# Decoder layer: attention work of a batch planned as six streams, and negated maxima transposed by one matmul per query tile

**Profiler page.** One profiled execution on the slowest core, in us unless ns is written; L12 is line 12 of the kernel. 1 busy time (PEld: TensorE's weight loads), 2 busy tenths in 40 slices (PEclk: granted clock), 3 DMA queues, 4 the chain that ended last, 5 costly groups with the idle time before them and its releaser, 6 DMA issues.

```text
span 3901.7 us, 48840 instructions
## 1 busy us (share of the span) xinstructions
PE 3433.5 (88%) x19713; PEld 2422.0 (62%) x19713; DVE 2115.2 (54%) x3890; ACT 1329.5 (34%) x1854; POOL 739.7 (19%) x601
## 2 busy tenths in 40 slices
PE   4678988899997888889999788889999888789998
PEld 3555554478875455458887455547887644447887
DVE  4565456556654455755765446655566544444554
ACT  1123333433322333343332333343332243343332
POOL 0021210022222021012233120102222211002331
PEclk9788899999998799989999889999999888889999
DMA  2011110011112111101112211101111211101111
GB/s 64 0 38 39 45 37 25 28 48 50 54 54 66 34 49 45 29 17 60 55 47 63 62 38 35 49 20 39 55 52 45 71 51 49 49 20 52 62 60 44
DMA packets 126083, 175.79 MB, mean 45 GB/s; under 512 B 19908, under 2 KB 88662, under 8 KB 125846
## 3 DMA queue, kind: packets, MB, share of 16 engines
q1 hardware_dynamic: 125858, 172.67, 15.2%
HBM read 148.47 MB, written 24.15 MB: 44 GB/s over the span
## 4 chain that ended last, share of the span: by engine, by line
PE 73%; DVE 12%; ACT 3%; issue 3%; DMA 1%; POOL 1%; SPq 1%; DVEq 0%; ACTq 0%; POOLq 0%
PE PS L1234 18%; PE PS L1248 17%; PE PS L892 7%; DVE mx L1738 6%; PE PS L1154 5%; PE PS L1133 5%; PE PS L1101 3%; PE PS L1182 3%; PE PS L1170 2%; PE PS L1162 2%; PE PS L1012 1%; PE PS L974 1%; PE PS L998 1%; PE PS L1116 1%; ACT qs L1356 1%
## 5 line engine op out<-in xcount | busy, mean ns | idle before, releaser
L1248 PE MATMUL PS<-mid,w 128*128 128x512 f32 x3072 | 779.0, 390 | 0.0
L1399 ACT ACTIVATE mid_in<-PS,eb 128x512 f32<-128x512 f32 x512 | 353.5, 691 | 968.4 <-PE PS L1234 968.3
L1248 PEld LDWEIGHTS PS<-mid,w 128*128 128x128 f32 x3072 | 577.6, 188 | 120.8
L1368 ACT ACTIVATE pt<-PS 128x1024 f32<-128x1024 f32 (+4 forms) x512 | 422.6, 863 | 524.2 <-PE PS L1136 266.3
L1881 DVE CAST mid<-mid_in 128x512 fp32r<-128x512 f32 x512 | 229.3, 448 | 557.7 <-ACT mid_in L1399 557.1
L1738 DVE TENSOR_REDUCE mx<-PS 128x4 f32<-128x616 f32 (+5 forms) x480 | 445.5, 959 | 132.5 <-PE PS L1105 86.6
L1133 PE MATMUL PS<-qs,keys 99*128 99x512 bf16 (+4 forms) x1024 | 302.1, 384 | 139.1 <-DVE mx L1738 80.7
L1883 DVE TENSOR_TENSOR mid<-mid_in,mid 128x512 fp32r<-128x512 f32 x512 | 383.2, 748 | 17.6
L1101 PE MATMUL PS<-keys,qs 96*128 96x154 bf16 (+4 forms) x1280 | 267.3, 323 | 86.7 <-DVE mx L1738 37.7
L1999 POOL TENSOR_TENSOR w<-w_in,w 128x512 fp32r<-128x512 f32 x128 | 212.3, 1660 | 535.0 <-ACT w L1391 535.0
L1133 PEld LDWEIGHTS PS<-qs,keys 99*128 99x128 bf16 (+1 forms) x1024 | 100.7, 111 | 271.5 <-DVE mx L1738 124.1
(11 more groups left out here) (243 smaller groups left out, 5138.8 us busy)
## 6 DMA issues: line engine op xcount, KB each, us to landing
w_in<-in_L_ffn_e_w SPq DMA_DIRECT2D x128, 256.0 KB, 2.8
w1a_in<-in_L_ffn_e_w SPq DMA_DIRECT2D x64, 256.0 KB, 2.7
w1b_in<-in_L_ffn_e_w SPq DMA_DIRECT2D x64, 256.0 KB, 3.4
keys<-k_store SPq DMA_DIRECT2D x48, 192.0 KB, 3.3
raw<-w_store SPq DMA_DIRECT2D x32, 256.0 KB, 3.4
oT<-w_store SPq DMA_DIRECT2D x32, 256.0 KB, 3.5
xq_store<-parts SPq DMA_DIRECT2D x16, 384.0 KB, 2.8
qs<-xq_store SPq DMA_DIRECT2D x32, 192.0 KB, 3.4
```

The source lines that it names most:

```text
L1248: m = nc.tensor.matmul(pair(use)[:, k * BANK:(k + 1) * BANK], w2[:, f, a, k * P:(k + 1) * P], mid[:, n % (LAG + 1), bb, :], start=(f == 0 ...
L1368: nc.scalar.activation(pt[0:ksz, index % 4, :, a:QW], pair(use).rearrange("p (j k) -> p j k", j=2)[0:ksz, :, a:QW], ACT.Exp, scale=SCALE). ...
L1399: nc.scalar.activation(mid_in[:, n % (LAG + 1), BANK:], PS[:, 6 + n % 2, :], ACT.Gelu, bias=eb1[:, e, f:f + 1]).then_inc(gelu_made, 1)
```

**Starting point.**

- time, median of 3: 3903.82 us (3898.26 to 3908.14)
- the profiled execution: 3903.03 us, span 3901.7 us
- PE busy: 3433.5 us, 88% of the span, 19,713 matmuls
- PE weight loads: 2422.0 us, 62%
- DVE busy: 2115.2 us, 54%
- ACT busy: 1329.5 us, 34%
- POOL busy: 739.7 us, 19%
- chain that ended last: PE 73%, DVE 12%, ACT 3%, issue 3%
- mean granted clock of PE: 0.917

**Task.**

```python
x = x + _L0_attn_ref(_layernorm(x), ...)                    # recurrence
x = x + _L0_xattn_ref(_layernorm(x), ctx_1024, ctx_1024, ...)  # cross attention
x = x + _L0_ffn_ref(_layernorm(x), ...)                     # self attention + mixture

def _L0_xattn_ref(q, k, v, Wq, bq, Wk, bk, Wv, bv, Wo, bo):
    logits = jnp.einsum('bhqd,bhkd->bhqk', qh, kh) * scale
    weights = jax.nn.softmax(logits, axis=-1)
    attn = jnp.einsum('bhqk,bhkd->bhqd', weights, vh)
    ...
def _block_fwd(x, ...):
    scores = jnp.einsum('bhqd,bhkd->bhqk', q, k) / hd ** 0.5
    scores = jnp.where(causal, scores, -jnp.inf)
    attn = jax.nn.softmax(scores, axis=-1)
    o = jnp.einsum('bhqk,bhkd->bhqd', attn, v)...
    a = o @ Wo + bo + x
    ...
    moe = jnp.einsum('bse,bsed->bsd', w, eo)
    return moe + a
```

**Patch.** The slots go. Six streams cover all units of a batch: reads of queries and keys, first passes, rows of maxima, second passes, ends, and the preparation of the later layers. At each step the planner takes the first stream, in a fixed order with the two passes last, that its model clock says is ready; a first pass that is over 1.25 units ahead of the second passes gives way to them. What a stream needs of another is asked afresh at each step.

The negated maxima were turned by one matmul per query tile and head, with a stationary block of 3 columns: 16 per unit, in two PSUM uses, each evicted by one 3x1024 copy on ACT. Now `neg` has 32 columns per head (3 used, the others zero from a memset at the start), one matmul per query tile turns all four heads (4 per unit, one PSUM use), and ACT lays the rows down by four 3x512 copies from partitions 0, 32, 64 and 96. `neg` is one buffer where it was two: unit u's waits for the matmuls of unit u-1. The tables of the model clock are changed along.

```diff
...
-SCAN_LENGTH, ATTENTION_LENGTH, MIXTURE_LENGTH, SHARE = 235.0, 677.0, 306.0, 0.6
-HOP, EARLY, FETCHED, PACE = 0.15, 0.3, 4.0, 1.0
+SCAN_LENGTH, ATTENTION_LENGTH, MIXTURE_LENGTH, SHARE = 235.0, 683.0, 300.0, 0.6
+HOP, EARLY, FETCHED, STORED, LEAD, NEVER = 0.15, 0.3, 4.0, 3.2, 1.25, 1e9
...
+def asked(ready):
+    return ready() if callable(ready) else ready
...
     def max_rows(self, b, s, n):
-        yield 0, self.rows_ready[b, s, n]
-        for j0 in range(0, HG, 2):
-            self.rows_ready[b, s, n] = self.through("act", "neg_rows", b, s, n, j0)
-        yield 1, self.room()
+        self.rows_ready[b, s, n] = self.through("act", "neg_rows", b, s, n)
...
-    def ahead(self, s, n):
...
-    def slot(self, b, u, other=None, amount=0.0):
...
+    def after_done(self, b, *needs):
+        return lambda: 0.0 if all(self.done[b, of] >= n for of, n in needs) else NEVER
+    def reads(self, b):
+        units_free = {2 * UNITS - 4: 10, 2 * UNITS - 3: 12, 2 * UNITS - 2: 13, 2 * UNITS - 1: 14}
+        for u, (s, n) in enumerate(self.units):
+            free = max(u - 2, units_free.get(u, 0), UNITS if s == SELF and 2 <= n < G else 0)
+            sources = [(b, s, 1, n // G)] + [(b, s, 0, n // G)] * (s == SELF)
+            yield 0.0, lambda: 0.0 if (self.done[b, "second"] >= free
+                                       and all(key in self.stored for key in sources)) else NEVER
+            stored = max(self.stored[key] for key in sources)
+            if s == SELF:
                 self.add("fetch", b, s, n)
...
-    def start(self, b):
...
+            self.add("fetch_q", b, s, n)
+            self.fetched[b, u] = max(self.clock.at["pe"], stored) + FETCHED
+    def first_stream(self, b):
+        for u, (s, n) in enumerate(self.units):
+            yield 0.0, lambda: self.fetched.get((b, u), NEVER)
+            steps = sum(1 for _ in self.groups(s, n))
+            for i, step in enumerate(self.first_pass(b, s, n)):
+                self.place["first"] = u + (i + 1) / (steps + 1)
+                yield step
+            yield 0.0, self.after_done(b, ("rows", u - 1))
+            self.rows_ready[b, s, n] = self.work("dve", 1.4, "neg", b, s, n)
+            self.place["first"] = u + 1
+            self.done[b, "first"] = u + 1
+            yield 1, self.room()
+    def row_stream(self, b):
+        for u, (s, n) in enumerate(self.units):
+            yield 0.0, lambda: max(self.rows_ready.get((b, s, n), NEVER), self.room())
+            self.max_rows(b, s, n)
+            self.done[b, "rows"] = u + 1
+            yield 1, 0.0
+    def second_stream(self, b):
+        for u, (s, n) in enumerate(self.units):
+            need = self.after_done(b, ("rows", u + 1), ("end", u - 1))
+            yield 0.0, lambda: max(need(), self.rows_ready.get((b, s, n), 0.0), self.room())
+            steps = sum(1 for k0, _ in BLOCKS[s] if s == CROSS or k0 < n // G * QW + QW)
+            for i, step in enumerate(self.second_pass(b, s, n)):
+                self.place["second"] = u + (i + 1) / (steps + 1)
+                yield step
+            self.place["second"] = u + 1
+            self.done[b, "second"] = u + 1
+            yield 0, self.room()
+    def end_stream(self, b):
+        for u, (s, n) in enumerate(self.units):
+            yield 0.0, lambda: self.pv_ready.get((b, s, n), NEVER)
+            yield from self.finish(b, s, n)
+            self.done[b, "end"] = u + 1
+    def join_stream(self, b):
+        yield 0.0, lambda: 0.0 if all(("m_out", b, q) in self.uses for q in range(NQ // 2, NQ)) else NEVER
+        yield from self.join_cross(b, 1)
+        yield from self.split_cross(b, 1)
+        for h in range(2):
+            yield 0.0, self.after_done(b, ("end", G * (h + 1)))
+            yield from self.join_self(b, h)
+        yield 0.0, self.after_done(b, ("end", UNITS + G))
+        yield from self.join_mixture(b, 0)
+        yield from self.pieces(b, 0, 0, PIECES // 2)
+    def attentions(self, b):
+        self.units = [(s, n) for s in (CROSS, SELF) for n in range(UNITS)]
+        self.place = {"first": 0.0, "second": 0.0}
+        self.done.update({(b, of): 0 for of in ("first", "rows", "second", "end")})
         if 1 < b + 1 < B:
             self.add("x_load", b + 1)
...
+        streams = {"read": self.reads(b), "rows": self.row_stream(b), "end": self.end_stream(b),
+                   "join": self.join_stream(b), "first": self.first_stream(b), "second": self.second_stream(b)}
+        ready = {of: 0.0 for of in streams}
+        while streams:
+            now, when = self.clock.at["pe"], {of: asked(ready[of]) for of in streams}
+            order = [of for of in streams if of not in ("first", "second")]
+            passes = [of for of in ("first", "second") if of in streams]
+            if self.place["first"] > self.place["second"] + LEAD:
+                passes.reverse()
+            able = [of for of in order + passes if when[of] <= now + EARLY]
+            of = able[0] if able else min(order + passes, key=lambda k: when[k])
+            assert when[of] < NEVER
+            self.clock.at["pe"] = max(now, when[of])
+            step = next(streams[of], None)
+            if step is None:
+                del streams[of]
+            else:
+                ready[of] = step[1]
+                yield step[0], lambda: min((asked(ready[k]) for k in streams), default=0.0)
     def pieces(self, b, e, first, last):
         for i in range(first, last):
             self.add("piece", b, e, i)
             yield 3, self.clock.run("pool", 1.7, self.clock.run("act", 0.6))
...
-    def attentions(self, b, first=0):
...
     def steps(self, b, first, last):
...
@@ -714,7 +751,7 @@
         st, mv, sc = sb("st", [P, HT, 6]), sb("mv", [P, HT, 2]), sb("sc", [P, 4, HT])
         va = sb("va_or_context_and_gl", [P, TT, H, HD + 1])
         mx, mx_rest = sb("mx", [P, 2, QT, HG]), sb("mx_rest", [P, QT, HG])
-        neg = sb("neg", [P, 2, QT, HG, 3], BF16)
+        neg = sb("neg", [P, QT, HG, P // HG], BF16)
         rq = sb("rq", [P, QT, HG])
         lg, top, ex, keep = (sb(n, [P, HT, e]) for n, e in (("lg", E), ("top", 8), ("ex", E), ("keep", E)))
         sm = sb("sm", [P, 2, HT])
@@ -1106,16 +1143,13 @@
                                                  masks_bf[:, 0, :], start=False, stop=True)
                 m.then_inc(psum_full, 1)
-            def neg_rows(b, s, n, j0):
-                use = uses["neg_rows", b, s, n, j0]
+            def neg_rows(b, s, n):
+                use = uses["neg_rows", b, s, n]
                 pe.wait_ge(neg_made, unit(b, s, n) + 1)
                 wait_free(pe, use)
-                for j in (j0, j0 + 1):
-                    for t in range(QT):
-                        c0 = (j - j0) * BANK + t * P
-                        m = nc.tensor.matmul(pair(use)[ROWS:ROWS + 3, c0:c0 + P],
-                                             neg[:, unit(b, s, n) % 2, t, j, :], ident_bf[:],
-                                             start=True, stop=True)
+                for t in range(QT):
+                    m = nc.tensor.matmul(pair(use)[:, t * P:(t + 1) * P], neg[:, t].rearrange("p j r -> p (j r)"),
+                                         ident_bf[:], start=True, stop=True)
                 m.then_inc(psum_full, 1)
             def second(b, s, n, i, j0):
@@ -1125,8 +1159,7 @@
                 a = max(k0 - q0, 0) if s == SELF else 0
                 diag = s == SELF and k0 >= q0
                 pe.wait_ge(ones_in, 16 * (b + 1))
-                for j in range(0, HG, 2):
-                    wait_evicted(pe, "neg_rows", b, s, n, j)
+                wait_evicted(pe, "neg_rows", b, s, n)
                 wait_free(pe, use)
                 for j in (j0, j0 + 1):
                     base = (j - j0) * BANK
@@ -1350,11 +1383,12 @@
                 nc.scalar.copy((va_x, va)[s][0:ksz, n, :, 0:HD],
                                pair(use)[0:ksz, 0:D].rearrange("p (h d) -> p h d", d=HD)).then_inc(evicted["act"], 1)
-            def neg_rows(b, s, n, j0):
-                use, u = uses["neg_rows", b, s, n, j0], unit(b, s, n) % 3
-                wait_full("neg_rows", b, s, n, j0)
-                nc.scalar.copy(qs[ROWS:ROWS + 3, u, j0:j0 + 2, :],
-                               pair(use)[ROWS:ROWS + 3].rearrange("p (j k) -> p j k", j=2)).then_inc(evicted["act"], 1)
+            def neg_rows(b, s, n):
+                use, u = uses["neg_rows", b, s, n], unit(b, s, n) % 3
+                wait_full("neg_rows", b, s, n)
+                for j in range(HG):
+                    m = nc.scalar.copy(qs[ROWS:ROWS + 3, u, j, :], pair(use)[j * P // HG:j * P // HG + 3, 0:QW])
+                m.then_inc(evicted["act"], 1)
             def second(b, s, n, i, j0):
                 use, q0 = uses["second", b, s, n, i, j0], n // G * QW
@@ -1418,6 +1452,7 @@
             nc.vector.memset(PS[:, 6:8, :], 0.0).then_inc(const_made, 1)
             own.step(nc.vector.memset(flat(Gm[:]), 0.0))
```

(110 more changed lines are left out.)

**Effect.** About level: a run takes 0.49% more time than it did.

| | before | changed |
|---|---|---|
| time, median of 15 runs | 3905.93 us (3896.17 to 3915.99) | 3923.80 us (3914.77 to 3932.66) |
| ratio to before | | 1.0049, 95% interval 1.0038 to 1.006 |
| span of the profiled execution | 3901.7 us | 3913.5 us |
| PE busy, matmuls | 3433.5 us, 19,713 | 3438.0 us, 18,945 |
| ACT busy | 1329.5 us | 1356.4 us |

A forecast was written before the change was run, and what follows sets the result against it. The prediction took PE, busy for 88% of the span, to bound the kernel. Its terms summed as 3904 - 47 + 10 - 50 = 3817 us, with a range of 3740 to 3895 us.

The forecast's parts named there:

- First term: Turning of the maxima, 16 to 4 matmuls per unit: some 64 us of PE time removed, 47 us taken as gained.
- Second term: ACT copies of the maxima, four of 512 columns for two: 21 us more in all, 10 us charged as lost.
- Third term: Streams put other units' work into PE's gaps in the attentions: a sixth of 316 us idle, 50 us gained.
- The named way to the slower side: In the attentions, preparation spent early leaves nothing to fill waits: 105 us more idle, about 3945 us; chance of slower 0.13.

**Why the prediction was wrong.**

Forecast were 3817 us, a gain of 2.2%, from three terms; measured were 3923.8 us, 0.49% slower than before (interval 0.38 to 0.60%).

**The step that failed.** The prediction priced the new laying down of the maxima (16 narrow matmuls to 4 wide ones, two PSUM uses to one, two copies to four) by its own matmuls and copies: 47 us gained, 10 us lost. What it does to the order of all other instructions stood at nothing, and the granted clock was to stay. It was to gain 37 us and cost 35 us: the streams with the old laying down take 3888.5 us, with the new one 3923.8 us. The other third of the miss is that the streams gained 17 us for the 50 us forecast.

**The main cause.** The new laying down costs more than the six streams gain. With the streams and the old laying down the ratio to before is 0.9956; with the new laying down as well it is 1.0049. Three quarters of that loss come not through the operations but through the order in which the planner puts all instructions once the laying down is one item with one PSUM use and other model times. The old operations in that new order take 3917.5 us (1.0027), the new operations in the old order 3899.0 us (0.9984). So the order costs 0.65 to 0.71%, 25 to 28 us. The operations cost 0.22 to 0.28%, 9 to 11 us, and that part is less sure, since its intervals overlap at their ends. The order of the instructions and the one PSUM use for two were not tried apart, but changing nothing except two model times in the changed kernel moved it by 0.46%, to 3910.7 us.

**Through what it costs.** PE's granted clock. Its median over all executions was 0.914 to 0.915 before, 0.9155 in the streams with the old laying down and 0.899 in the changed kernel. Between the last two both the order and the operations lower it: the new order by 0.0085 to 0.0105, the new operations by 0.006 to 0.008. Among the executions of one kernel a thousandth of clock goes with about 2.9 us. By that estimate the changed kernel would be 29 us faster than the one before at the same clock, and the fall of the clock by 0.015 costs some 44 us.

The profiled executions say the same; of both kernels it is the fastest one. PE's clock was 0.919 in the streams with the old laying down and 0.901 in the changed kernel. Its levels are 1.2 and 2.4 GHz, so a mean of 0.919 over 3874 us is 628 us at the lower level and 0.901 over 3913.5 us is 775 us. PE's idle time grew by 23 us (452.4 to 475.5 us), while its busy time grew by 16.5 us although 768 matmuls had gone. The Trainium skill, "TensorE: Matmul & The Clock Gate", section "Terms", gives the loss as the time at the lower clock times (1 - K/N), with one half for 1.2 of 2.4 GHz. By it the estimate for the 147 us added is up to 73 us; the busy time fits if the removed matmuls gave some 50 us back. What in the new order keeps PE at the lower clock more often is not shown. The number and sizes of PE's gaps of 150 ns and more in the last batch's attentions are close in both: 92 gaps and 68.6 us with the old laying down, 89 gaps and 68.2 us changed. The same page, section "A second HAM failure mode: psum-queue depth-cycling", tells of short idle times between groups of matmuls that make the clock swing; the traces have such gaps in every version and do not say which of them matter.

**First term, 64 us of PE time removed, 47 us of them gained: about right at an unchanged clock, but the clock took it.** Issuing each of the four wide matmuls four times puts 768 matmuls back into the changed kernel. PE's busy time grows by 33 us and its idle time falls by under 4 us, so they did not run in the shadow of a wait. At one clock they cost an estimated 38 us. But the median clock rises from 0.899 to 0.909, and the measured time goes from 3924 to 3933 us by medians, from 1.0049 to 1.0056 by ratios, which is 3 us and within both intervals. So by this run such matmuls cost PE time and give most of it back through the clock, and taking them away does the reverse. Whether PE's share of the chain of waits, 73% over the whole kernel, was the right share for this line was not tested.

**Second term, 10 us for longer copies: mechanism absent.** The size of the copies was right, 2.30 us per unit for 2.01 us where 2.34 was estimated. Splitting each 3x1024 copy in two, with the order of PE's instructions unchanged, took 3886.5 us against 3888.5 us. In the changed kernel the second pass waits 6.1 us in all for the copied rows. The small cost of the new operations shows as idle time of PE: 20 us more in the old order, 12 us more in the new one. Part of it stands before the transposing matmuls, whose wait for the last instruction of the negation rose from 16.3 to 21.5 us in the old order. DVE's four instructions for the negated maxima write with a wider stride and took 0.203, 0.185, 0.203 and 0.229 us where they took 0.183, 0.175, 0.182 and 0.186 us before, 0.09 us per unit or 6 us in all on the way to the second pass. Neither that nor the single buffer was tried by itself.

**Third term, 50 us from the streams: direction right, size off.** They gained 0.44% (17 us). PE's idle time fell by 16 us in the whole kernel (468.2 to 452.4 us), not by 50. Most of it lies in the attentions that run alone: 84 us of the last batch's 428 us before, 70 us of 394 with the streams and the old laying down. The second pass's waits for the maxima fell from 80.7 to 51.7 us. But 62 us of waits that no row explains came before first passes, where there had been 20.

**The named way to the slower side.** It had 105 us more idle time in the attentions as its cause, preparation being used up early and nothing left to fill in, and 3945 us as its time. The time went to that side, but by another way: PE's idle time in the whole kernel grew only from 468 to 475 us. A change of the clock was nowhere in the sum.

**What to carry to other kernels.**

When a planner makes the order, an edit of one operation is two edits: try the new operations in the old order, and the old operations in the new one, before giving the operation the blame or the credit. Here changing only the model times of one item moved the kernel by 0.46%, more than the 0.22 to 0.28% of the operations themselves. Issuing a line several times over prices it, but look at busy time, idle time and clock as well as at the total. Here 33 us of added busy time and a clock higher by 0.01 nearly cancelled, and the total alone would have called the matmuls free. Take the clock from all executions, since that of one profile can stand at the edge of its kernel's spread.

**What the runs showed of the hardware.**

- The mean granted clock and PE's idle time are separate losses. Among the kernels with streams the median clock ranged from 0.899 to 0.9155. Two with the same 2539 matmuls in the last attentions and 70 and 68 us of idle time were 8.3 us apart, at clocks of 0.90 and 0.86.
- Added matmuls raised the clock and gained no time. With 768 more the median was 0.909 against 0.899, and the lowest of six executions (0.905) lay above the highest of 15 (0.902).
- The time of one kernel's executions moves with the clock: 2.4 to 3.4 us for each thousandth of its mean, with correlations of -0.90 to -0.99. Two profiles with the same instructions on PE, at clocks of 0.919 and 0.915, differed by 13.8 us in PE's busy time and by 1.1 us in its idle time.
- An ACT copy from PSUM of 3x1024 took 1.004 us and one of 3x512 0.575 us.
- A wide transposing matmul is no dearer in the records than a narrow one, 0.219 us in the median for both; its weight load of 128 columns took 0.098 us and that of 3 columns 0.085 us.
